# A GNN layer: the addition of the h0 block to x, once per round, moved from GpSimd to VectorE

## The diff under test

In layer 0 the loop of GpSimd no longer waits for h0 and no longer adds it to x. VectorE does the same addition, of the same block, after it has finished step 3 of each round in the main loop, and after the last step of a round in the last main round and in the extra rounds. ScalarE's side (`next_h0`) is unchanged: it waits for `h0_added` and announces `h0_set`.

```diff
                             pool.wait_ge(feat_in[u], i * 16 + 16)
                             pool.wait_ge(r_set, s + 1)
                             pool.tensor_tensor(product[:, u % HALF, :, :], edge_f[:, u, :, :], v_all, ALU.mult).then_inc(product_set, 1)
-                            if u == 0:
-                                pool.wait_ge(h0_set, i + 1)
-                                alone(pool)
-                                block_x = xn[:, bass.ds(i, 1), :].rearrange("p a d -> p (a d)")
-                                pool.tensor_tensor(block_x, block_x, h0[:, :], ALU.add).then_inc(h0_added, 1)
...
+                    def add_h0(r):
+
+                        v.wait_ge(h0_set, r + 1)
+                        alone(v)
+                        block_x = xn[:, bass.ds(r, 1), :].rearrange("p a d -> p (a d)")
+                        v.tensor_tensor(block_x, block_x, h0[:, :], ALU.add).then_inc(h0_added, 1)
+
...
                             one_hot(s + HALF, (u + HALF) % RING)
                             finish(s, u, s, b)
+                            if u == HALF:
+                                add_h0(i)
                     for u in range(RING):
                         s = M - RING + u
                         b = base_at(v, s)
                         one_hot(s + HALF, (u + HALF) % RING)
                         finish(s, u, s, b)
+                    add_h0(M // RING - 1)
                     with v.Fori(0, x) as i:
                         for u in range(RING):
                             entry = entry_at(v, i * RING + u)
                             one_hot(i * RING + (M + u + HALF), (u + HALF) % RING)
                             finish(i * RING + (M + u), u, group_of(v, entry), base_of(v, entry))
+                        add_h0(i + M // RING)
```

## The computation

```python
h = maximum(layernorm(x), 0)
# layer 0
e = silu(edge_attr_16 @ W_emb + b_emb) @ W_lin + b_lin
x = x + (h + segment_sum(e, dst, 12500))
# layer 1
h = maximum(layernorm(x), 0)
logits = z_src @ a_src + z_dst @ a_dst + (edge_attr_64 @ We.T) @ a_e
x = x + segment_sum(softmax_by_dst(leaky_relu(logits))[:, None] * z_src, dst, 12500)
```

## Baseline

| | before |
|---|---|
| median of 3 runs | 4544.63 us |
| lowest, highest | 4527.52, 4547.49 us |
| time of the profiled execution | 4547.99 us |
| span of its profile | 4546.4 us |
| PE busy in the span | 3411.1 us (75%) |
| DVE busy | 3492.8 us (77%) |
| POOL busy | 3213.3 us (71%) |
| ACT busy | 924.8 us (20%) |

### Profiler output for the unedited kernel

One profiled execution on the slowest core, in us unless ns is written; L12 is line 12 of the kernel. 1 busy time (PEld: TensorE's weight loads), 2 busy tenths in 40 slices (PEclk: granted clock), 3 DMA queues, 4 the chain that ended last, 5 costly groups with the idle time before them and its releaser, 6 DMA issues. The chain is left out here.

```text
span 4546.4 us, 122185 instructions
## 1 busy us (share of the span) xinstructions
PE 3411.1 (75%) x30053; PEld 2904.6 (64%) x30053; DVE 3492.8 (77%) x15234; ACT 924.8 (20%) x2597; POOL 3213.3 (71%) x3260
## 2 busy tenths in 40 slices
PE   0199999994257777777600999999999979999942
PEld 0077777764246666666500898999988967777731
DVE  4499999985279999999960988888888767777712
ACT  0055555553100000000000222222222211111100
POOL 0199999980777777777686777777777277777771
PEclk9999999995677767767655788888888899999955
DMA  2355555551367777777525334434434179999855
GB/s 110 103 163 163 162 162 163 163 148 65 81 171 210 211 208 210 210 209 210 162 82 157 104 105 106 109 105 106 106 108 107 38 252 301 300 305 303 292 154 140
DMA packets 514073, 745.92 MB, mean 164 GB/s; under 512 B 101045, under 2 KB 363306, under 8 KB 512848
## 3 DMA queue, kind: packets, MB, share of 16 engines
q1 hardware_dynamic: 278476, 396.39, 26.9%
q0 software_dynamic: 86048, 182.32, 17.9%
q10 hardware_dynamic: 149494, 166.69, 12.0%
HBM read 567.52 MB, written 177.38 MB: 164 GB/s over the span
## 5 line engine op out<-in xcount | busy, mean ns | idle before, releaser
L1029 POOL DMA_INDIRECT gath<-z_table,src_g x2225 | 2228.9, 1002 | 707.9 <-issue 669.3
L1111 PE MATMUL ps_q<-q_part,low_hot 128*128 128x98 bf16 x9375 | 714.0, 247 | 297.2 <-DVE low_hot L1143 285.2
L1111 PEld LDWEIGHTS ps_q<-q_part,low_hot 128*128 128x128 bf16 x9375 | 599.9, 120 | 411.4 <-DVE low_hot L1143 411.4
L1151 DVE SCALAR_TENSOR_TENSOR picked<-high_row,high_e,ps_q 128x98 bf16<-128x98 f32 x3125 | 786.6, 309 | 23.3 <-PE ps_q L1111 1.3
L1522 PE MATMUL ps_a<-high_hot,low_hot 128*128 128x98 f32 x4096 | 716.1, 333 | 42.8 <-ACT piece_a L1476 14.9
L1522 PEld LDWEIGHTS ps_a<-high_hot,low_hot 128*128 128x128 f32 x4096 | 638.4, 232 | 120.4 <-issue 39.5
L1565 DVE TENSOR_SCALAR high_hot<-count_row,digit_c,alpha_c 128x98 f32<-128x98 f32 x2048 | 694.3, 339 | 1.8 <-issue 1.7
L1761 PE MATMUL ps_w<-rows,hot 128*64 128x128 f32 x4500 | 594.4, 284 | 113.2 <-DMA rows<-stage 64.8
L1564 DVE TENSOR_SCALAR low_hot<-count_row,digit_c 128x128 f32<-128x128 f32 x2048 | 578.6, 283 | 120.1 <-PE ps_a L1522 101.4
L614 POOL TENSOR_TENSOR product<-edge_f,v_edge 128x320 f32<-128x320 f32 x630 | 655.1, 1072 | 5.1 <-DVE r_e L744 5.1
L1761 PEld LDWEIGHTS ps_w<-rows,hot 128*64 128x64 f32 x4500 | 500.8, 141 | 146.9 <-issue 84.1
(11 more groups left out here) (310 smaller groups left out, 2647.6 us busy)
## 6 DMA issues: line engine op xcount, KB each, us to landing
rows<-stage SPq DMA_DIRECT2D x456, 320.0 KB
edge_f<-in_ea ACTq DMA_DIRECT2D x636, 160.0 KB, 2.4
low_b<-lo_tab SPq DMA_DIRECT2D x625, 160.0 KB
stage<-gath SPq DMA_DIRECT2D x193, 320.0 KB
stage<-gath ACTq DMA_DIRECT2D x148, 320.0 KB
gath<-z_table,src_g POOLq DMA_INDIRECT x2225
stage<-gath POOLq DMA_DIRECT2D x104, 320.0 KB
ea<-in_ea SPq DMA_DIRECT2D x636, 40.0 KB, 2.0
```

Source lines behind the costliest of these rows:

```text
L1029: pool.indirect_dma_start(rows[:, j, :], None, z_table, bass.IndirectOffsetOnAxis(ap=src_g[:, t:t + 1], axis=0)).then_inc(rows_in, 16)
L1111: ins = pe.matmul(ps_q[u][:, j * HI:(j + 1) * HI], low_hot[:, u, j * P:(j + 1) * P], q_part[:, k, :], start=(k == 0), stop=(k == 2))
L1151: ins = v.scalar_tensor_tensor(out=picked[:, u, j, :], in0=high_row[:, :], scalar=high_e[:, bass.ds(t, 1)], in1=ps_q[u][:, j * HI:(j + 1) ...
```

## A guess before measuring

GpSimd was taken to set layer 0's pace at 7.61 us a round; after the change 7.25 us was expected, saving 0.36 us 105 times, 38 us: 4544.6 - 38 = 4507 us, range 4484 to 4537 us.

## Timing with the edit

Change in run time: +0.86%.

The changed kernel takes 4578.11 us (median of 4 runs, 4576.59 to 4582.11) against 4542.27 us (4 runs): 0.86% slower, ratio 1.0086 with a 95% interval of 1.0061 to 1.0111. The profiled executions have spans of 4580.5 and 4546.4 us.

The account below looks back on a forecast made before the run.

Parts of the forecast that it names:

- GpSimd set the pace of layer 0: Layer 0: GpSimd's round of six steps takes 7.61 us, including 0.79 us addition and 0.59 us wait for h0.
- TensorE's 1.19 us a step puts a floor of 7.1 us under the round: Layer 0: TensorE starts a group every 1.19 us without waits, so its round is at least 7.1 us.
- ScalarE's h0 costs TensorE some tenths on top: Layer 0: ScalarE's h0 still comes between two Silus once a round and costs TensorE some tenths.
- VectorE pays 0.28 us for the addition: Layer 0: the addition on VectorE costs some 0.28 us, estimated between 0.21 us and about 0.5 us, giving 7.2 us.
- VectorE had room, 6.9 us busy in a round: Layer 0: VectorE is idle 0.69 us in a round, so busy 6.9 us before it takes the addition.
- the wait for h0 adds nothing on VectorE: Layer 0: h0 is ready about three steps before VectorE wants it, so no new wait arises.
- The other side: Layer 0: addition 0.79 us on VectorE atop six 1.19 us steps; round 7.9 us, 4575 us; slower by over 0.5%: chance 0.06.
- The forecast of 4507 us: Whole kernel: a round of 7.25 us saves 0.36 us, 105 times, 38 us, from 4544.6 us.

## Looking back

### Why the prediction was wrong

The main cause, outright: on VectorE the addition is, beside `hot`, a second operation with two inputs in SBUF (where the kernel's tensors lie; PSUM is where TensorE's sums go), and such operations and GpSimd's product take turns. The addition takes VectorE's turn, a product goes next, and the `hot` right behind the addition waits for that product: 1.15 us in place of 0.47 to 0.62. With h0 put in PSUM, so that the addition has one input in SBUF, the kernel takes 4513.01 us (0.9927 of before) and not 4578.11 us (1.0086); halving the number of `ps_s` banks, which that kernel needed to make room, leaves 4579.86 us when it is done alone.

The steps of the prediction, one by one:

- That GpSimd set the pace of layer 0, and that its addition and its wait for h0 cost time: right. With the addition left out altogether the kernel takes 4509.46 us, and a round of six steps falls from 7.54 to 7.12 us. Part of that pace was itself waiting for VectorE: a product had a mean of 1074 ns, and 864 ns once `hot` had one input in SBUF.
- That TensorE's 1.19 us a step puts a floor of 7.1 us under the round: right, as far as the runs go. Three kernels came down to it (7.12 us without the addition, 7.11 us with `cols`, the constant that `hot` compares with, copied to PSUM, 7.16 us with h0 in PSUM), none below. That ScalarE's h0 costs TensorE some tenths on top is not seen in them: all three still make h0 once a round.
- That VectorE pays 0.28 us for the addition, an estimate between the 0.21 us of `acc` and the 0.5 us of `hot`: this is the step that failed. The instruction took 0.42 us, and in the round it cost 0.70 us (7.82 against 7.12 us without it). What the term left out is the turn. For an addition that is not held, 0.28 us was right: 0.27 us with h0 in PSUM, and 0.28 us with both inputs in SBUF where it starts as a product ends (the kernel with `cols` in PSUM). The rows were read as prices of the work, and they held waits: `hot` had a mean of 588 ns before the change, and takes 490 to 494 ns with `cols` in PSUM; the product, at 1074 ns, then takes 857 to 872 ns. The trace before showed it. One operation of one size had a least, a median and a most far apart, on both engines (first line 300 to 900 us, second 250 to 950 us), and `hot` took 0.49 and 0.65 us within a few steps:

```profile
L732 DVE TENSOR_TENSOR hot<-cols,offs x477: 491/618/1217, 299.6 to 899.3; 128x320 f32<-128x320 f32 x159
```
```profile
L614 POOL TENSOR_TENSOR product<-edge_f,v_edge x558: 852/1110/1218, 249.2 to 949.3; 128x320 f32<-128x320 f32 x186
```
```profile
601.72 0.49 DVE L732 TENSOR_TENSOR hot<-cols,offs 128x320 f32<-128x320 f32 x1
...
604.73 0.65 DVE L732 TENSOR_TENSOR hot<-cols,offs 128x320 f32<-128x320 f32 x1
```

- That VectorE had room, 6.9 us busy in a round: the room was there (with h0 in PSUM the addition fits in a round of 7.16 us), but not for an operation that must take turns with GpSimd.
- That the wait for h0 adds nothing on VectorE: right; the addition's idle time is 0.0 us.
- The other side, in which the addition takes 0.79 us on VectorE and the kernel 4575 us: near in time by luck, as the mechanism was another. The addition took 0.42 us; the rest went into `hot`, whose mean rose by 154 ns six times a round.

The forecast of 4507 us would have held for the addition that it had in mind, one that takes no turn: 4513.01 us was measured for it.

The Trainium skill states the rule, in "SBUF — State Buffer", section "Who interferes with whom": a VectorE instruction with two SBUF inputs contends with a GpSimd instruction that reads SBUF, and whichever comes second is blocked until the first is through. This case's runs agree: `hot` takes 471 to 1154 ns with two SBUF inputs, and 490 to 494 ns with one. The section also has it that VectorE's `tensor_reduce` never contends on this chip, and here the reduction stayed between 468 and 476 ns in the changed kernel while GpSimd multiplied beside it.

What stays open: the second slow `hot` of a round, at the turn of the loop (1.12 us in the changed kernel, behind 0.25 us of waiting for `offs`). It is a wait for a product too: it starts 0.08 to 0.10 us after a product did, and it is gone with `cols` in PSUM. With the addition moved to right behind `hot` it starts just ahead of the product, and takes 0.49 us. What decides which of the two starts first was not taken apart. With h0 in PSUM it is still there (1.07 us), and the round is 7.16 us all the same.

### What to carry to other kernels

Before work is moved from GpSimd to VectorE, see where its operands lie: an addition with both inputs in SBUF cost 0.70 us a round beside GpSimd's products, the same one with an input in PSUM 0.04 us (7.16 against 7.12 us). Two or three sharply different durations of one operation of one size are a sign that some of them hold a wait, and their mean is then no price; look at the least and the most, and at what the other engine did meanwhile. Two operations that need a turn should not stand back to back on one engine: the second waited out GpSimd's turn, whichever of the two it was (`hot` 1.15 us, the addition 0.95 us). That another operation between them would help is argued from this and was not tried.

### What the runs showed of the hardware that was not expected

- The waits are whole turns, not a slower rate. Right behind the addition `hot` took 1.15 us, and right behind `hot` the addition took 943 to 955 ns; each ended only after GpSimd's product did, `hot` 0.35 us and the addition 0.15 us after it in every round. Where GpSimd had to wait for `hot`, the product took 1.1 us in place of 0.86 us.
- Who waits hangs on who starts first, by less than 0.1 us: a `hot` that started 0.09 us after a product took 1.12 us and the product 0.86 us, one that started 0.03 us ahead of it took 0.49 us and the product 1.18 us.
- Moving one input of `hot` to PSUM freed GpSimd as well: its product fell from a mean of 1011 ns to 864 ns, with nothing changed on GpSimd.
